# Layer norms that centre with one product by I - J/128 left in PSUM, and table products of the adaptive norms handed over by halves in another order

## The chip, the core and the metric

The kernel runs on one core of one Trainium2 chip. The core has a matrix engine (PE, with its weight loads shown apart as PEld), a vector engine (DVE), a scalar engine for functions such as square, logarithm and exponential (ACT), a fourth engine (POOL), and a queue that issues transfers (SP). Each runs its own list of instructions in order, and they meet at semaphores. SBUF is the working memory; PSUM is the memory that products are written to, here one tensor `ps` of eight banks with 512 float32 columns each.

The metric is the device time of one launch in microseconds (us). Three runs of the kernel before took 700.85, 702.45 and 705.65 us, a median of 702.45.

## The reference

The kernel computes one network on an input of 4 sequences with 256 positions and 128 features, 1024 tokens in all: an attention block, an adaptive-norm block with a quantised feed-forward, a differential attention, and a two-layer local transformer. The change lies in the layer norms: three in the adaptive-norm block and one in each of the two layers. Cut to these:

```python
def _ln(x, g, b):
    m = jnp.mean(x, axis=-1, keepdims=True)
    v = jnp.mean((x - m) ** 2, axis=-1, keepdims=True)
    return (x - m) * jax.lax.rsqrt(v + EPS) * g + b

h = _ln(x, pw_g[pathway_ids], pw_b[pathway_ids])          # tables, one row for each token
h = _ln(h, cp_g[compartment_ids], cp_b[compartment_ids])
t = _ln(x, tm_g[time_steps], tm_b[time_steps])
s = _ln(x, ms_g[scale_type], ms_b[scale_type])
cat = jnp.concatenate([w[0] * h, w[1] * t, w[2] * m, w[3] * n, w[4] * r, w[5] * s], axis=-1)
return _ln(jax.nn.silu(cat @ int_W1 + int_b1) @ int_W2 + int_b2, int_g, int_be)
...
# in each of two layers
h = (h - mu) / jnp.sqrt(var + 1e-05) * lg + lb
```

## The kernel before

**Layout.** Everything lies with the 128 features on the partitions and the 1024 tokens along the free axis, so a tensor of this size is 128x1024 float32. A product writes at most 512 columns, so each is made in two `halves`. In the trace one such float32 product of 128x512 is two MATMUL instructions; the listed order shows it as one row. The mean over features is a sum over partitions, so it is a product too: with `meanm`, a 128x128 matrix whose elements are all 1/128, which gives each partition the mean of its column.

**A layer norm** (`pe_norm`, `act_norm`, `dve_norm`; numbered by `u`: 0, 1, 2 in the adaptive block, 3 and 4 in the layers) runs through three engines, half by half:

1. PE: the mean of the source, into banks 0 and 1 (L485).
2. DVE: source minus mean, into `ln_c` in SBUF (L511).
3. ACT: square of `ln_c` into `ln_s` (L499).
4. PE: the mean of the squares, which is the variance, into banks 2 and 3 (L490).
5. ACT: loads the table of the logarithm (L494), takes the logarithm (L503), loads the table of the exponential, takes exp of minus one half of it (L506), which is the reciprocal of the deviation.
6. DVE: `ln_c` times that (L518).

**The adaptive block** (`pe_adaln`, `act_adaln`, `dve_adaln`). Gain and shift of a token are rows of a table. PE picks them with a product of the table with a one-hot matrix (L651): two halves for the gain into banks 4 and 5, two for the shift into banks 6 and 7, four products for each of the four tables, called 0 (`pw`) to 3 (`cp`). `modulate` on DVE multiplies by the gain (L709) and adds the shift (L710), 128x1024 each. Norm 0 (of `x1T`) gives `xn`; tables 0, 1 and 2 make `h1`, `tn` and `sn` of it. Norm 1 (of `h1`) gives `hn`, and table 3 makes `h2`. `join` on PE (L665) adds four products with parts of `int_W1`, of x1T, tn, sn and h2, two halves each, into banks 0 and 1; ACT takes Silu of the sum (L695), PE multiplies by `int_W2` into banks 2 and 3 (L684), ACT adds a bias (L699), and norm 2 ends the block. DVE then applies gain and shift of the norm (L721) and quantises the result in `dve_quant_ffn` (L831 to L837).

The order is written out by hand. On PE before the change: mean of norm 0, all of table 0, variance of norm 0; mean of norm 1, all of table 1, variance of norm 1, first joining pair, table 2, second pair, table 3, third and fourth pair. Each of tables 1 to 3 waits for the whole `modulate` before it, since they share banks 4 to 7.

**What stands before it.** `pe_bump` ends with the last of several `turn`s (L329, four transposes) and eight transposes of the attention's result into banks 0 and 1 (L344); DVE adds the input to them, which gives `x1T` (L473). The one-hot matrices are made by POOL long before (L640).

**What stands beside it.** POOL clears two large stacks for a later stage (`pool_clear_stacks`): a memset of 128x16384 bf16 (L958), started when norm 2 has been centred, a second one (L959), and a third (L961) behind them.

**Loads.** The constant matrices come in packs, one transfer each, issued by SP at the start; `meanm` lies in pack 2.

Of the kernel before, what the change touches and what calls it, by code (L numbers as in the profile page):

```python
# [15 lines left out]
ALU = mybir.AluOpType  # L16
# [3 lines left out]
P = 128  # L20
B, S = 4, 256
TOK = B * S
# [21 lines left out]
    [("ident", P), ("mean", P), ("small", 8), ("ones_row", P)],  # L44
# [32 lines left out]
def build_program(nc, packs, ids, tri, z_dram, zq_dram, qk_dram, max_dram, out):  # L77
    ctx = ExitStack()
    with ctx:
# [68 lines left out]
        meanm = w("mean")  # L148
# [111 lines left out]
        def pe_bump(pe):  # L260
# [218 lines left out]
        ln_c, ln_s, ln_n = at(0, TOK), at(TOK, TOK), at(2 * TOK, TOK)  # L479

        def pe_norm(pe, u, src, between=None, ready=None):
# [26 lines left out]
        def dve_norm(dve, u, src, dst, name, between=None):  # L508
# [133 lines left out]

        def pe_adaln(pe):
            def gather(i):

                name = TABLES[i]
                if i:
                    pe.wait_ge(*prepared((None, "h1_ready", "t_norm_ready", "s_norm_ready")[i]))
                for part in range(2):
                    for n in range(2):  # L650
                        last = mm(banks(4 + 2 * part)[:, halves[n]], w(name)[:, part * P:(part + 1) * P],  # L651
                                  onehot[name][:, halves[n]], start=True, stop=True)
                last.then_inc(sem("gathered"), 1)

            pe.wait_ge(sem("onehots"), 3)
            pe.wait_ge(*prepared("x1_ready"))
# [3 lines left out]
            def join(i):  # L660
# [3 lines left out]
                for n in range(2):  # L664
                    last = mm(banks(0)[:, halves[n]], wi, src[:, halves[n]], start=(i == 0), stop=(i == 3),  # L665
# [4 lines left out]
            pe_norm(pe, 0, x1T, lambda: gather(0))  # L670
            pe.wait_ge(*prepared("h1_ready"))
            pe_norm(pe, 1, h1, lambda: gather(1))
            pe.wait_ge(sem("ln_centred"), 4)
            join(0)
            gather(2)
            join(1)
            gather(3)
            join(2)
            join(3)
            for n in range(2):  # L680
                pe.wait_ge(sem("int_act"), 2 * n + 2)
                if n == 0:
                    pe.wait_ge(sem("ln_rstd"), 4)
                mm(banks(2)[:, halves[n]], w("int_W2"), zmid[:, halves[n]], start=True, stop=True).then_inc(sem("int_product2"), 1)  # L684
# [3 lines left out]
        def act_adaln(act):  # L688
# [5 lines left out]
            for b in range(B):  # L694
                act.activation(zmid[:, bat[b]], banks(0)[:, bat[b]], ACT.Silu,  # L695
                               bias=int_bias[:, b:b + 1]).then_inc(sem("int_act"), 1)
            for n in range(2):
                act.wait_ge(sem("int_product2"), n + 1)
                act.activation(z2[:, halves[n]], banks(2)[:, halves[n]], ACT.Identity,  # L699
# [3 lines left out]
        def dve_adaln(dve):  # L703
            link = chained(dve)
# [1320 lines left out]
```

## Time and profile before

| | us |
|---|---|
| median of the three runs | 702.45 |
| span of the profiled execution (the page gives no other time of it) | 701.3 |
| PE busy in the span | 490.7 (70%) |
| DVE busy | 411.3 (59%) |
| ACT busy | 279.1 (40%) |
| POOL busy | 197.3 (28%) |
| share of PE in the chain that ended last | 50% |
| share of DVE in it | 25% |
| share of ACT in it | 13% |

How to read it: one execution was recorded. Busy time of an engine is the time with an instruction on it; a busy engine is not always the one that is waited for. The chain that ended last is followed back from the last instruction: at each step to what released it, or to the instruction ahead of it on its engine. The granted clock of PE is given as a share of full speed: 1.00 is 2.4 GHz, 0.50 is 1.2 GHz.

### The profile page before, as it was taken

The numbers are of one execution on the slowest core, as the hardware profiler recorded it, in microseconds if no ns is written. First come the engines' busy times: TensorE is split into PE (matmuls) and PEld (weight loads), VectorE is DVE, ScalarE is ACT, GpSimd is POOL, SyncE is SP. The second block draws the span as 40 slices with busy tenths as digits, with TensorE's granted clock in tenths as the row PEclk, the third lists the DMA queues.
The fourth block names the chain that finished last, engine by engine and source line by source line (L and its number), as shares of the span: only waits on it lengthen the run. The fifth ranks groups of instructions, "written<-read, shape, count | busy, mean of one in ns | idle before, by whom it ended". The sixth has DMA issues, their size and how long they took to land.

```text
span 701.3 us, 7547 instructions
## 1 busy us (share of the span) xinstructions
PE 490.7 (70%) x2801; PEld 284.5 (41%) x2802; DVE 411.3 (59%) x640; ACT 279.1 (40%) x611; POOL 197.3 (28%) x96
## 2 busy tenths in 40 slices
PE   4984875871037225699402789989996899899967
PEld 4572322320013113355201754358852343488522
DVE  4327993436976327942599956656642566556423
ACT  0313993424020400178211017537725176387341
POOL 4520600009930000000297405414410064143200
PEclk9995999896568757799955799999998999999989
DMA  8007000000000575000000000000000000000000
GB/s 347 32 2 273 26 1 0 0 1 0 0 0 0 102 112 56 6 7 1 1 0 0 1 0 1 1 1 1 3 0 0 1 0 1 0 2 1 1 0 30
DMA packets 9338, 17.75 MB, mean 25 GB/s; under 512 B 2790, under 2 KB 7718, under 8 KB 8918
## 3 DMA queue, kind: packets, MB, share of 16 engines
q1 hardware_dynamic: 9302, 17.28, 9.4%
q8 instruction: 22, 0.36, 0.2%
q14 instruction: 14, 0.11, 0.1%
HBM read 14.92 MB, written 2.36 MB: 25 GB/s over the span
## 4 chain that ended last, share of the span: by engine, by line
PE 50%; DVE 25%; ACT 13%; DMA 6%; issue 4%; SPq 1%; POOL 0%; DVEq 0%; ACTq 0%
PE ps L1508 6%; ACT arena L372 5%; PE ps L1574 4%; PE ps L1538 3%; PE ps L1453 3%; PE ps L1462 3%; DMA qk_scratch<-arena 3%; PE ps L1522 3%; DVE sm L1204 3%; DMA arena<-qk_scratch 2%; DVE arena L1320 2%; PE ps L1444 2%; PE ps L651 2%; PE ps L1481 2%; PE ps L1558 2%
## 5 line engine op out<-in xcount | busy, mean ns | idle before, releaser
L1661 POOL TENSOR_TENSOR arena<-arena 128x1024 f32<-128x1024 f32 x16 | 37.7, 2359 | 88.0 <-DVE arena L1700 88.0
L1508 PE MATMUL ps<-arena 128*128 128x128 f32 (+1 forms) x256 | 53.5, 328 | 5.2 <-DVE arena L1712 3.9
L1099 ACT ACTIVATE arena<-ps 128x1024 f32<-128x1024 f32 x32 | 31.0, 1021 | 65.0 <-PE ps L1013 64.9
L1307 POOL TENSOR_TENSOR arena<-arena 128x1024 f32<-128x1024 f32 x5 | 15.1, 3031 | 147.4 <-ACT arena L1281 146.9
L1270 PE MATMUL ps<-pack_sb,arena 128*128 128x128 f32 x160 | 23.7, 321 | 40.3 <-DVE arena L1320 30.9
L1204 DVE TENSOR_REDUCE sm<-ps 128x8 f32<-128x2048 f32 (+1 forms) x19 | 35.8, 1945 | 24.8 <-PE ps L1053 24.8
L1053 PE MATMUL ps<-arena 128*128 128x256 bf16 x128 | 24.2, 354 | 37.3 <-DMA arena<-qk_scratch 28.8
L1732 DVE TENSOR_REDUCE sm<-ps 128x4 f32<-128x512 f32 (+1 forms) x32 | 26.4, 825 | 37.9 <-PE ps L1510 36.1
L1508 PEld LDWEIGHTS ps<-arena 128*128 128x128 f32 x256 | 38.5, 190 | 15.4 <-DVE arena L1712 6.1
L372 ACT ACTIVATE arena<-ps,sm 128x256 f32<-128x256 f32 x112 | 41.0, 919 | 9.4 <-PE ps L305 9.4
L1270 PEld LDWEIGHTS ps<-pack_sb,arena 128*128 128x128 f32 x160 | 23.1, 235 | 40.9 <-DVE arena L1320 31.2
L1641 ACT ACTIVATE l_probs<-ps,sm 128x128 f32<-128x128 f32 (+1 forms) x64 | 30.1, 483 | 16.8 <-DVE sm L1733 16.5
L1668 POOL TENSOR_TENSOR l_probs<-l_probs,sm 128x512 f32<-128x512 f32 (+1 forms) x16 | 20.0, 1253 | 50.9 <-DVE sm L1740 50.9
L1574 PE MATMUL ps<-arena,pack_sb 128*128 128x512 f32 x48 | 25.9, 706 | 11.5 <-DVE arena L1779 11.5
L1053 PEld LDWEIGHTS ps<-arena 128*128 128x128 bf16 x128 | 14.6, 123 | 46.3 <-issue 23.5
L1453 PE MATMUL ps<-arena,pack_sb 128*128 128x512 f32 x64 | 30.6, 598 | 3.2 <-DVE arena L1413 3.2
L1462 PE MATMUL ps<-arena,pack_sb 128*128 128x512 f32 x64 | 30.1, 592 | 0.0
L1510 PE MATMUL ps<-tri_sb,ident_bf 128*128 128x128 bf16 (+1 forms) x128 | 29.8, 232 | 0.0
L1599 ACT ACTIVATE arena<-ps 128x1024 f32<-128x1024 f32 x16 | 16.4, 1022 | 33.5 <-DVE arena L1695 28.1
L1538 PE MATMUL ps<-arena 128*64 128x128 f32 x384 | 28.0, 281 | 0.5 <-ACT arena L1623 0.5
L958 POOL MEMSET arena<- 128x16384 bf16 x1 | 13.8, 13751 | 44.8 <-DVE arena L511 44.8
L314 PE MATMUL ps<-arena 128*8 128x256 f32 x256 | 18.4, 408 | 9.2 <-DVE arena L435 9.0
(325 smaller groups left out, 1170.4 us busy)
## 6 DMA issues: line engine op xcount, KB each, us to landing
pack_sb<-pack SPq DMA_DIRECT2D x2, 2118.5 KB, 10.4
pack_sb<-pack SPq DMA_DIRECT2D x1, 1876.0 KB, 10.8
qk_scratch<-arena SPq DMA_DIRECT2D x4, 384.0 KB, 8.0
arena<-qk_scratch SPq DMA_DIRECT2D x4, 384.0 KB
arena<-qk_scratch SPq DMA_DIRECT2D x4, 256.0 KB
pack_sb<-pack SPq DMA_DIRECT2D x1, 1001.5 KB, 6.7
arena<-pack SPq DMA_DIRECT2D x1, 979.0 KB, 4.8
pack_sb<-pack SPq DMA_DIRECT2D x1, 836.5 KB, 12.1
```

The source lines that it names most:

```text
L372: act.activation(bump[h % 3][:, (2 * b + jt) * S:(2 * b + jt + 1) * S], zq_of(h, b), ACT.Abs, bias=zk_neg[:, (2 * b + jt) * H + h:(2 * b + ...
L1053: last = mm(ps[:, c:c + S], stacked(q_st, h + r, b * S + qt * P, P), stacked(k_st, h + r, b * S, S), start=True, stop=True)
L1099: act.activation(probs[u % 4], banks(2 * (u % 2)), ACT.Exp, scale=HD ** -0.5).then_inc(sem("probs_ready"), 1)
L1204: dve.tensor_reduce(nm[:, h:h + heads, 2 * b:2 * b + 2], banks(bank, heads).rearrange("p (r q k) -> p r q k", r=heads, q=2), AX.X, ALU.max ...
L1270: last = mm(banks(4)[:, tile[t]], g_av[eng][n % len(g_av[eng])][:, tile[t]], idt, start=(i == 0 and t % 4 == 0), stop=(i == len(G_SUMS) - ...
L1453: last = mm(banks(2 * (j % 2))[:, halves[n]], qkv[:, j * P:(j + 1) * P], hs[:, halves[n]], start=True, stop=True)
L1462: last = mm(banks(4)[:, halves[n]], rot, hs[:, halves[n]], start=True, stop=True)
L1508: mm(ps[:, o:o + n], q_l[h][:, tile[t]], k_l[h // 2][:, k0:k0 + n], start=True, stop=False, skip_group_check=True)
L1538: last = mm(ps[x * LD:(x + 1) * LD, (6 + u % 2) * BANK + pair * P:(6 + u % 2) * BANK + (pair + 1) * P], v_l[:, v0:v0 + LD], l_probsT[u % 2 ...
L1574: last = mm(banks(4 * (i % 2) + 2 * part)[:, halves[n]], w("w1", l)[:, (part * GT + i) * P:(part * GT + i + 1) * P], h2n[:, halves[n]], st ...
L1641: last = act.activation(l_probs[u % NL][:, (2 * i + 2) * P - n:(2 * i + 2) * P], ps[:, o:o + n], ACT.Exp, bias=l_bias[u % NL][:, i:i + 1], ...
L1661: pool.tensor_tensor(k_l[j % 4], k_l[j % 4], l_rot[j % 2], ALU.add).then_inc(sem("l_roped"), 1)
```

## The change

It has two parts.

**The centring.** A new constant `centre`, the identity minus 1/128 everywhere, stands in pack 2 behind `mean`. The first product of a norm is now made with it, so banks 0 and 1 hold the centred source itself. The subtraction on DVE and its buffer `ln_c` are gone: ACT squares straight from the banks, and DVE's last multiplication reads the centred value from the banks. The banks thus stay in use until that multiplication. For this reason `join` now adds up in banks 2 and 3, behind the logarithms of norm 1 (`ln_log`), and the product with `int_W2` goes to banks 0 and 1, behind `h2`. POOL's first memset waits for the second square of norm 2 where it waited for its second subtraction.

**The tables.** A table's products are handed over in two parts: `gathered` counts gain and shift apart, and a new semaphore `gain_applied` tells PE that the gain's banks have been read. The gain of tables 1 to 3 waits for that alone, the shift for the whole `modulate` before, as it did. Table 0's gain moves ahead of the eight transposes that end `pe_bump`, its shift right behind them. Table 1 moves behind the variance of norm 1. On DVE the `modulate` of table 1 comes before the last multiplication of norm 1, and stands no longer between norm 1's centring and it.

```diff
-    [("ident", P), ("mean", P), ("small", 8), ("ones_row", P)],
+    [("ident", P), ("mean", P), ("centre", P), ("small", 8), ("ones_row", P)],
...
             turn(H // 2 - 1)
+            pe.wait_ge(sem("onehots"), 3)
+            pe_gather(pe, 0, 0)
             pe.wait_ge(sem("ctx_ready"), H // 2)
             for t in range(NT):
                 nc.tensor.transpose(banks(0)[:, tile[t]], ctx_tok[:, tile[t]], idt).then_inc(sem("ctx_T"), 1)
+            pe_gather(pe, 0, 1)
...
-                mm(banks(0)[:, halves[n]], meanm, src[:, halves[n]], start=True, stop=True).then_inc(sem("ln_mean"), 1)
-            if between:
-                between()
+                mm(banks(0)[:, halves[n]], centre, src[:, halves[n]], start=True, stop=True).then_inc(sem("ln_centred"), 1)
...
-                act.activation(ln_s[:, halves[n]], ln_c[:, halves[n]], ACT.Square).then_inc(sem("ln_square"), 1)
+                act.activation(ln_s[:, halves[n]], banks(0)[:, halves[n]], ACT.Square).then_inc(sem("ln_square"), 1)
...
-            for n in range(2):
-                dve.wait_ge(sem("ln_mean"), 2 * u + n + 1)
-                dve.tensor_tensor(ln_c[:, halves[n]], src[:, halves[n]], banks(0)[:, halves[n]],
-                                  ALU.subtract).then_inc(sem("ln_centred"), 1)
-            if between:
-                between()
             for n in range(2):
                 dve.wait_ge(sem("ln_rstd"), 2 * u + n + 1)
-                dve.wait_ge(sem("ln_centred"), 2 * u + n + 1)
-                dve.tensor_tensor(dst[:, halves[n]], ln_c[:, halves[n]], ln_s[:, halves[n]],
+                dve.tensor_tensor(dst[:, halves[n]], banks(0)[:, halves[n]], ln_s[:, halves[n]],
                                   ALU.mult).then_inc(sem(name), 1)
...
+        def pe_gather(pe, i, part):
+
+            name = TABLES[i]
+            if i and part == 0:
+                pe.wait_ge(sem("gain_applied"), i)
+            if i and part == 1:
+                pe.wait_ge(*prepared((None, "h1_ready", "t_norm_ready", "s_norm_ready")[i]))
+            for n in range(2):
+                last = mm(banks(4 + 2 * part)[:, halves[n]], w(name)[:, part * P:(part + 1) * P],
+                          onehot[name][:, halves[n]], start=True, stop=True)
+            last.then_inc(sem("gathered"), 1)
...
-            pe_norm(pe, 0, x1T, lambda: gather(0))
+            pe.wait_ge(*prepared("x1_ready"))
+            pe_norm(pe, 0, x1T)
             pe.wait_ge(*prepared("h1_ready"))
-            pe_norm(pe, 1, h1, lambda: gather(1))
-            pe.wait_ge(sem("ln_centred"), 4)
+            pe_norm(pe, 1, h1)
+            pe_gather(pe, 1, 0)
+            pe_gather(pe, 1, 1)
+            pe.wait_ge(sem("ln_log"), 4)
             join(0)
-            gather(2)
+            pe_gather(pe, 2, 0)
+            pe_gather(pe, 2, 1)
             join(1)
-            gather(3)
+            pe_gather(pe, 3, 0)
+            pe_gather(pe, 3, 1)
             join(2)
             join(3)
...
-            pool.wait_ge(sem("ln_centred"), 6)
+            pool.wait_ge(sem("ln_square"), 6)
```

The order on PE from the last transposes of `pe_bump` to the first products behind norm 1, before: L344 are the transposes, L485 the means, L651 the table products, L490 the variances, L665 the first joining pair.

```order
L344 MATMUL ps<-pack_sb,arena 128x128 [waits ctx_ready]
L344 MATMUL ps<-pack_sb,arena 128x128 x7
L485 MATMUL ps<-x1T,pack_sb 128x512 [waits passed_dve,onehots]
L485 MATMUL ps<-x1T,pack_sb 128x512
L651 MATMUL ps<-arena,pack_sb 128x512 x4
L490 MATMUL ps<-arena,pack_sb 128x512 [waits ln_square] x2
L485 MATMUL ps<-arena,pack_sb 128x512 [waits passed_dve]
L485 MATMUL ps<-arena,pack_sb 128x512
L651 MATMUL ps<-arena,pack_sb 128x512 [waits passed_dve]
L651 MATMUL ps<-arena,pack_sb 128x512 x3
L490 MATMUL ps<-arena,pack_sb 128x512 [waits ln_square] x2
L665 MATMUL ps<-x1T,arena 128x512 [waits ln_centred]
```

And the same place after it, where the transposes are L346, the centring products L488, the table products L645 and the variances L491:

```order
L645 MATMUL ps<-arena,pack_sb 128x512 [waits onehots]
L645 MATMUL ps<-arena,pack_sb 128x512
L346 MATMUL ps<-pack_sb,arena 128x128 [waits ctx_ready]
L346 MATMUL ps<-pack_sb,arena 128x128 x7
L645 MATMUL ps<-arena,pack_sb 128x512 x2
L488 MATMUL ps<-x1T,pack_sb 128x512 [waits passed_dve]
L488 MATMUL ps<-x1T,pack_sb 128x512
L491 MATMUL ps<-arena,pack_sb 128x512 [waits ln_square] x2
L488 MATMUL ps<-arena,pack_sb 128x512 [waits passed_dve]
L488 MATMUL ps<-arena,pack_sb 128x512
L491 MATMUL ps<-arena,pack_sb 128x512 [waits ln_square] x2
L645 MATMUL ps<-arena,pack_sb 128x512 [waits gain_applied]
```

Table 0 stands around the transposes instead of inside norm 0, and nothing stands any more between the two products of a norm and its variance products.

The order on DVE from x1T to the `modulate` of table 2, before: L473 is x1T, L511 the subtraction, L518 the last multiplication of a norm, L709 and L710 gain and shift.

```order
L473 TENSOR_TENSOR x1T<-ps,pack_sb 128x1024 [waits ctx_T]
L511 TENSOR_TENSOR arena<-x1T,ps 128x512 [waits ln_mean] x2
L518 TENSOR_TENSOR arena<-arena 128x512 [waits ln_centred,ln_rstd] x2
L709 TENSOR_TENSOR arena<-ps,arena 128x1024 [waits gathered,xn_ready]
L710 TENSOR_TENSOR arena<-ps,arena 128x1024 [waits dve_chain]
L511 TENSOR_TENSOR arena<-arena,ps 128x512 [waits ln_mean] x2
L709 TENSOR_TENSOR arena<-ps,arena 128x1024 [waits gathered]
L710 TENSOR_TENSOR arena<-ps,arena 128x1024 [waits dve_chain]
L518 TENSOR_TENSOR arena<-arena 128x512 [waits ln_centred,ln_rstd] x2
L709 TENSOR_TENSOR arena<-ps,arena 128x1024 [waits gathered]
```

And after it, where the last multiplication of a norm is L512, and gain and shift are L706 and L709:

```order
L476 TENSOR_TENSOR x1T<-ps,pack_sb 128x1024 [waits ctx_T]
L512 TENSOR_TENSOR arena<-ps,arena 128x512 [waits ln_rstd] x2
L706 TENSOR_TENSOR arena<-ps,arena 128x1024 [waits gathered,xn_ready]
L709 TENSOR_TENSOR arena<-ps,arena 128x1024 [waits gathered,gain_applied]
L706 TENSOR_TENSOR arena<-ps,arena 128x1024 [waits gathered]
L709 TENSOR_TENSOR arena<-ps,arena 128x1024 [waits gathered,gain_applied]
L512 TENSOR_TENSOR arena<-ps,arena 128x512 [waits ln_rstd] x2
L706 TENSOR_TENSOR arena<-ps,arena 128x1024 [waits gathered]
```

Both pairs of subtractions are gone, the multiplications read `ps`, and each addition of a shift waits for its own part of `gathered`.

## Rows read from the trace of the kernel before

**Rows 1.** The page's first line: span and instructions.

```profile
span 701.3 us, 7547 instructions
```

**Rows 2.** The chain of waits, 105 to 173 us: start us, us, engine, tile, line.

```profile
110.51 1.24 DVE x1T L473
...
111.88 1.95 PE ps L485 x4
113.84 3.43 PE ps L651 x8
117.27 1.73 PE ps L490 x4
...
119.73 1.28 ACT L506
...
125.55 3.78 PE ps L485 x4
...
149.19 2.00 PE ps L665 x4
...
154.87 2.00 PE ps L485 x4
...
160.93 1.28 ACT L506
```

**Rows 3.** Timeline of PE, 107 to 113 us: start, us, instruction [idle before, releaser].

```profile
108.28 0.66 PE L329 MATMUL ps<-pack_sb,arena 128*128 128x128 f32 x4 [0.54 <-DVE arena L435]
109.38 1.09 PE L344 MATMUL ps<-pack_sb,arena 128*128 128x128 f32 x8 [0.45 <-DVE arena L443]
```

**Rows 4.** Timeline of all engines, 104 to 172 us, at norm 2.

```profile
156.89 0.69 DVE L511 TENSOR_TENSOR arena<-arena,ps 128x512 f32<-128x512 f32 x1 [0.17 <-PE ps L485]
...
157.61 0.63 ACT L499 ACTIVATE arena<-arena 128x512 f32<-128x512 f32 x1 [0.23 <-DVE arena L511]
157.63 13.75 POOL L958 MEMSET arena<- 128x16384 bf16 x1 [44.78 <-DVE arena L511]
```

**Rows 5.** Windows of PE at norm 1: us, PE busy, granted clock, DMA, GB/s.

```profile
123.00:124.00 1.00, 0.00 (x0) 0.83 0.00 0
...
125.50:126.50 1.00, 0.95 (x1) 0.50 0.00 0
...
130.00:130.50 0.50, 0.50 (x2) 0.52 0.00 0
130.50:131.00 0.50, 0.50 (x2) 1.00 0.00 0
```

**Rows 6.** Windows of PE at the products behind norm 4, same columns.

```profile
677.60:678.60 1.00, 0.97 (x1) 0.50 0.00 0
...
682.60:683.60 1.00, 1.00 (x2) 0.58 0.00 0
```

**Rows 7.** Single lines and groups: durations in ns, min/median/max, first and last start.

```profile
L511 DVE TENSOR_TENSOR arena<-arena,ps x8: 686/689/690, 127.7 to 669.4; 128x512 f32<-128x512 f32 x8
L499 ACT ACTIVATE arena<-arena x10: 629/629/631, 113.7 to 670.1; 128x512 f32<-128x512 f32 x10
L518 DVE TENSOR_TENSOR arena<-arena x10: 683/688/693, 121.7 to 676.0; 128x512 f32<-128x512 f32 x10
L503 ACT ACTIVATE arena<-ps,pack_sb 128x512 f32<-128x512 f32 x6 | 4.0, 683 | 3.8 <-PE ps L490 3.8
```

**Rows 8.** Timeline of all engines, 163 to 236 us, behind norm 2.

```profile
164.21 7.72 DVE L721 TENSOR_SCALAR arena<-arena,pack_sb 128x1024 f32<-128x1024 f32 x1
...
186.21 14.20 DVE L835 TENSOR_SCALAR c_hi<-arena 128x1024 bf16<-128x1024 f32 x1
```

**Rows 9.** Groups by form, DVE, 105 to 215 us: busy us, mean ns, idle before.

```profile
L845 DVE TENSOR_SCALAR arena<-arena,sm 128x1024 f32<-128x1024 f32 x3 | 2.2, 750 | 0.0
```

**Rows 10.** DMA issues: tile, count, KB each, median us to landing.

```profile
pack_sb<-pack SPq DMA_DIRECT2D x1, 196.0 KB, 6.8
```

**Rows 11.** Timeline of all engines, 0 to 30 us.

```profile
19.83 1.53 PE L547 MATMUL ps<-pack_sb 64*128 64x4 f32 x6
```

More of the change, by code:

```diff
@@ L473, in dve_bump_main, with pe_norm @@
             dve.tensor_tensor(x1T[:], banks(0), x_in, ALU.add).then_inc(sem("x1_ready"), 1)
-        ln_c, ln_s, ln_n = at(0, TOK), at(TOK, TOK), at(2 * TOK, TOK)
-        def pe_norm(pe, u, src, between=None, ready=None):
+        ln_s, ln_n = at(TOK, TOK), at(2 * TOK, TOK)
+        def pe_norm(pe, u, src, ready=None):
             for n in range(2):
@@ L641, in pool_onehots @@
                                    ALU.is_equal).then_inc(sem("onehots"), 1)
-        def pe_adaln(pe):
[L644 to L656, printed above, removed]
+        def pe_gather(pe, i, part):
[8 more added lines that the diff above has]
+            last.then_inc(sem("gathered"), 1)
+        def pe_adaln(pe):
             parts = [(int_mnr, x1T, None), (int_w[:, P:2 * P], tn, "t_norm_ready"),
@@ L664, in join @@
                 for n in range(2):
-                    last = mm(banks(0)[:, halves[n]], wi, src[:, halves[n]], start=(i == 0), stop=(i == 3),
+                    last = mm(banks(2)[:, halves[n]], wi, src[:, halves[n]], start=(i == 0), stop=(i == 3),
                               skip_group_check=True)
@@ L682, in pe_adaln @@
                 if n == 0:
-                    pe.wait_ge(sem("ln_rstd"), 4)
-                mm(banks(2)[:, halves[n]], w("int_W2"), zmid[:, halves[n]], start=True, stop=True).then_inc(sem("int_product2"), 1)
+                    pe.wait_ge(*prepared("h2_ready"))
+                mm(banks(0)[:, halves[n]], w("int_W2"), zmid[:, halves[n]], start=True, stop=True).then_inc(sem("int_product2"), 1)
             pe.wait_ge(sem("z2_ready"), 2)
@@ L694, in act_adaln @@
             for b in range(B):
-                act.activation(zmid[:, bat[b]], banks(0)[:, bat[b]], ACT.Silu,
+                act.activation(zmid[:, bat[b]], banks(2)[:, bat[b]], ACT.Silu,
                                bias=int_bias[:, b:b + 1]).then_inc(sem("int_act"), 1)
@@ L698, in act_adaln @@
                 act.wait_ge(sem("int_product2"), n + 1)
-                act.activation(z2[:, halves[n]], banks(2)[:, halves[n]], ACT.Identity,
+                act.activation(z2[:, halves[n]], banks(0)[:, halves[n]], ACT.Identity,
                                bias=w("int_b2")).then_inc(sem("z2_ready"), 1)
@@ L703, in dve_adaln @@
         def dve_adaln(dve):
-            link = chained(dve)
             def modulate(i, dst, src, name):
-                dve.wait_ge(sem("gathered"), i + 1)
-                link(dve.tensor_tensor(dst, banks(4), src, ALU.mult))
+                dve.wait_ge(sem("gathered"), 2 * i + 1)
+                dve.tensor_tensor(dst, banks(4), src, ALU.mult).then_inc(sem("gain_applied"), 1)
+                dve.wait_ge(sem("gain_applied"), i + 1)
+                dve.wait_ge(sem("gathered"), 2 * i + 2)
                 dve.tensor_tensor(dst, banks(6), dst, ALU.add).then_inc(sem(name), 1)
-            dve_norm(dve, 0, x1T, xn, "xn_ready")
+            dve_norm(dve, 0, xn, "xn_ready")
             dve.wait_ge(sem("xn_ready"), 2)
             modulate(0, h1, xn, "h1_ready")
-            dve_norm(dve, 1, h1, hn, "hn_ready", lambda: modulate(1, tn, xn, "t_norm_ready"))
+            modulate(1, tn, xn, "t_norm_ready")
+            dve_norm(dve, 1, hn, "hn_ready")
             modulate(2, sn, xn, "s_norm_ready")
@@ L718, in dve_adaln @@
             modulate(3, h2, hn, "h2_ready")
[L719 removed]
+            dve_norm(dve, 2, cT, "c_norm")
             dve.wait_ge(sem("c_norm"), 2)
@@ L1901, in tables @@
     got = {"cosq": cos * scale, "sinq": sin * scale * sign, "cosk": cos / scale, "sink": sin / scale * sign}
-    return {k: np.tile(v.T, (2, 1)).astype(np.float32) for k, v in got.items()}
+    centre = np.eye(P) - 1.0 / P
+    return {"centre": centre.astype(np.float32), **{k: np.tile(v.T, (2, 1)).astype(np.float32) for k, v in got.items()}}
 def kernel(**inputs):
```

7 lines of the change are left out of this document (3 added, 4 removed).

## The prediction, before the changed kernel ran

> **What bounds the kernel now.** Read the span first [rows 1], then the chain of waits from 110 to 161 us, where most of the change works [rows 2]. No engine is the bound there: the chain passes from PE to ACT to DVE and back, each waiting for the other's last result, so an operation taken out of it is worth its own length unless another wait then ends last. Three more views say where that holds: the timeline of PE at the last turns before the adaptive norms [rows 3], the timeline of norm 2 with its centring on DVE [rows 4], and the windows with the granted clock [rows 5, 6]. The last view is the timeline behind norm 2 [rows 8], in which neither PE nor ACT counts: DVE's tensor_scalar operations L721 and L835 last 7.72 and 14.20 us there, where one of the same shape takes 0.75 elsewhere [rows 9]. L721 ends at 171.94, 0.56 after POOL's first memset (157.63 + 13.75 = 171.38) [rows 4, 8]. The reader is to see that such a DVE operation waits for the memset to end.
>
> **Pack 2** grows by 128 columns, 64 KB beside its 196 KB. The 196 KB landed 6.8 us after their issue, so 64 more are at most 2.2 us [rows 10]. I take nothing: the first product that reads the packs behind it stands on PE at 19.83, behind other products [rows 11], and the loads were issued in the first microseconds. Without that cover 2.2 us would be lost.
>
> **Step 1, table 0 goes ahead of norm 0.** Four products of L651 took 3.43 us, so one is 0.86 us at the full clock and half a table 1.72 [rows 2]. The first half now stands between the last turn (four transposes from 108.28, all issued by about 108.75) and the eight transposes of L344, which started at 109.38 [rows 3]. They start at 108.75 + 0.1 + 1.72, about 110.55, which is 1.15 later, and x1T with them. The second half (1.72) lies beside the end of the transposes and beside x1T's addition on DVE (1.24), and sticks out by about 0.1. So norm 0's first product starts 1.27 later, at 113.15. Nothing else is queued on PE there, and ACT is idle.
>
> **Step 2, the centring.** In norm 2, which has no table in it, DVE started the second half's subtraction 2.02 us after the norm's first product (154.87), and ACT's square followed 0.72 behind that [rows 2, 4]. The square can now start where the subtraction did. The subtraction took 0.689 in every norm, the square 0.629 from SBUF. A square from PSUM is not in the trace: I bound it by 0.629 and by ACT's logarithm of a 128x512 piece from PSUM, 0.683, and take the latter, since it reads the same memory [rows 7]. The norm's last multiplication now takes its centred operand from PSUM: 0.688 with two SBUF inputs (L518), 0.689 with one from PSUM (L511), so nothing. A norm gets 0.72 - 0.055 = 0.66 shorter up to its table load, or 0.72 with the square at its lower bound.
>
> The Trainium skill speaks against the second of these (VectorE: DVE Perf Modes, section "The TRN2 errata"): by its cycle table a PSUM source costs VectorE 62 cycles more than SBUF, and ScalarE 52 fewer. The rows of L511 and L518 show no such difference on VectorE, and the logarithm against the square points the other way on ScalarE. By its figures a norm would gain about 0.70 (an estimate), and the sum below would be 0.1 larger.
>
> **Norm 0** took 119.73 - 111.88 = 7.85 us from its first product to ACT's second table load, because its variance products stood behind table 0's four. Norm 2 took 160.93 - 154.87 = 6.06 [rows 2]. Norm 0 will now take 6.06 - 0.66 = 5.40, and the load starts at 113.15 + 5.40 = 118.55, 1.18 earlier. From there to norm 1 nothing changes: its first product starts at 124.37 instead of 125.55.
>
> **Step 3, norm 1 to the joined product.** From there PE has 24 products, in the old order and the new: 2 centring, 2 variance, 12 table, 8 joining. They took 125.55 to 151.19 (149.19 + 2.00), 25.64 us [rows 2]. At the full clock they need 24 x 0.86 = 20.6. They start at the half clock: it reads 0.50 at the first product and comes back at 130.48 (0.52 over the half microsecond to 130.5, then 1.00), 4.9 us after the start, which costs half of that, 2.5 [rows 5]. With 0.27 for the last product's way out, 23.4; the other 2.3 were PE waiting for DVE between tables. In the new order a product is always ready. A gain half needs only that the multiplication before has read its banks; a shift half needs DVE's addition, and a joining pair (1.72) covers that (1.24 and about 0.3 of hand-over) with some 0.15 to spare. Norm 1's last multiplication, now queued on DVE behind tn's two operations, isn't needed until h2, about 6 us later, and the first joining pair's new wait, for both logarithms, ends while table products still run. So the joined product is ready at 124.37 + 23.4 = 147.75, **3.44 us earlier**. If the cover fails each time, 2.3 of it come back.
>
> **Step 4, norm 2 gives nothing.** POOL's first memset started behind the second subtraction, 2.76 us after norm 2's first product; now it starts behind the second square, 2.02 + 0.68 + 0.02 = 2.72 after it. The 0.66 that norm 2 saves brings L721 sooner to a memset that ends, counted from the norm's start, when it did. The 3.44 pass through whole, since the memsets start with the norm. Were the hold gone, 0.66 more would come out.
>
> **Step 5, the two layers' norms** (the last rows of L511 and L499 lie there [rows 7]) have the subtraction and the square on the chain and neither a table nor a memset beside them: 2 x 0.66 = 1.32. Should another wait end last there, nothing.
>
> **Sum:** 3.44 + 1.32 = 4.76 off the profiled execution's span of 701.3: 696.5. The page gives no other time of that execution; the median of the runs, 702.45, lies 1.15 above the span, and I take that as unchanged: **697.7 us**, 0.7% less. About 1% is what a measurement of this kernel can tell from no change.
>
> **The rivals.**
>
> *Norm 1 meets the full clock.* PE had no product from 119.0 (117.27 + 1.73) to 125.55, and the clock fell in the microsecond from 123 [rows 2, 5]. If it didn't fall, 2.5 more would be saved: 695.2, faster by 1.03%. It would need a shorter idle time, but norm 0's variance now ends at about 117.0 and norm 1 starts at 124.4: 7.4 us instead of 6.6. Chance 0.10.
>
> *The handovers don't hide.* PE's stalls ended on DVE's additions, and the same additions remain, with margins of 0.15 us against them. Then 2.3 of the 4.76 go: 2.5 saved, 700.0. Chance 0.15.
>
> *The other side: the clock stays low through the stream.* At its start variance products now wait for squares where table products stood. I see no gap: at the half clock the first square can start 2.1 us in (where L511's row starts, 127.7), the second 1.7 later, while the centring pair lasts 3.4 and each variance product 1.7. But another low start, under steady products, lasted 5.8 us (from 677.63, with 0.58 over the window to 683.6) [rows 6]. Each further low microsecond costs 0.5: after 9.5 of them the gain is gone, and low to the end the stream lasts 41.2 instead of 23.1, which gives 715.8. Chance 0.05.
>
> *The forecast itself:* 0.70.
>
> **How the numbers follow.** Bounds of the forecast's own terms: a low start of 5.8 costs 0.45; layer norms at nothing, 1.3; half of the handovers, 1.15. On the other side a low start of only 3.4, the centring pair's length, saves 0.75, and norm 2's saving with the lower squares 0.8. The runs before spread from 700.85 to 705.65, so 1 to 1.5 for a median comes on top. That makes 695.0 to 700.5 for the forecast alone; with the first rival below and the second above, and the third left out, 694.0 to 701.0. Faster by over 1% (under 695.4): the first rival and 0.05 of the forecast's lower end, 0.15. Slower by over 1%: the third, 0.05. The rest, 0.80, lies within 1%.
>
> **What would show it.** In the profile after: two table products ahead of the last transposes, and x1T about 1.15 us later; ACT's square starting straight behind norm 0's centring product; no PE stall over 0.3 us from norm 1 to the joined product, which ends near 147.75; L721 still held until the first memset ends, and all behind it 3.4 us earlier; norms 3 and 4 shorter by 0.66 each up to the second table load. A PE stall in front of a shift half, a square of over 0.75 us, or a low clock past 131 would prove the step that it belongs to wrong.

## The result, and the profile after

The changed kernel takes 697.06 us (median of 16 runs, 691.69 to 701.38), the kernel before in the same comparison 702.43 (16 runs, 698.12 to 706.51). The ratio is 0.9909, with an interval of 0.988 to 0.9939: 0.9% less time. The forecast was 697.7, within 694.0 to 701.0.

| | before | after |
|---|---|---|
| span of the profiled execution, us | 701.3 | 695.7 |
| PE busy, us | 490.7 | 488.9 |
| DVE busy, us | 411.3 | 405.1 |
| ACT busy, us | 279.1 | 278.1 |

Line numbers after: the centring product is L488, the square L500, the first table load L495, the variance L491, the logarithm L504, the second table load L507, the last multiplication L512, the table products L645, the joining pairs L658, gain and shift L706 and L709, the Silu of the joined product L693.

The chain of waits after, where [rows 2] showed it before (start us, us, engine, tile, line; x4 stands for two products):

```profile
108.26 0.66 PE ps L329 x4
108.92 1.72 PE ps L645 x4
110.64 0.87 PE ps L346 x8
111.51 1.72 PE ps L645 x4
...
114.98 0.60 ACT arena L500
...
118.26 1.28 ACT L507
...
124.08 3.48 PE ps L488 x4
127.57 1.81 PE ps L491 x4
...
143.11 3.45 PE ps L658 x8
...
146.58 0.85 ACT arena L693 x2
...
150.24 2.00 PE ps L488 x4
```

From 124.08 to 146.56 all eight rows are PE's (the first two and the last stand here), and each begins where the one ahead ends: PE waits for nobody between norm 1 and the joined product, which is ready 4.63 us earlier than the 151.19 of [rows 2]. Ahead of it the two halves of table 0 stand around the transposes L346, and the square L500 follows norm 0's centring product at once.

The timeline after, at x1T and norm 0 and then, in the place of [rows 4, 8], at norm 2 and behind it (start, us, engine, line, instruction, idle before and who ended it):

```profile
111.55 1.22 DVE L476 TENSOR_TENSOR x1T<-ps,pack_sb 128x1024 f32<-128x1024 f32 x1 [2.24 <-PE ps L346]
113.06 1.88 PE L488 MATMUL ps<-x1T,pack_sb 128*128 128x512 f32 x4
...
152.91 13.75 POOL L958 MEMSET arena<- 128x16384 bf16 x1 [39.02 <-ACT arena L500]
158.82 8.38 DVE L721 TENSOR_SCALAR arena<-arena,pack_sb 128x1024 f32<-128x1024 f32 x1
166.60 14.30 POOL L959 MEMSET arena<- 128x16384 bf16 x1
167.24 1.22 DVE L831 TENSOR_REDUCE sm<-arena 128x1 f32<-128x1024 f32 x1
...
170.87 10.58 DVE L834 TENSOR_SCALAR arena<-arena,sm 128x1024 f32<-128x1024 f32 x1
180.95 14.18 POOL L961 MEMSET arena<- 32x16384 bf16 x1
181.48 14.20 DVE L835 TENSOR_SCALAR c_hi<-arena 128x1024 bf16<-128x1024 f32 x1
195.72 1.23 DVE L837 SCALAR_TENSOR_TENSOR c_lo<-arena,c_hi 128x1024 bf16<-128x1024 f32 x1
```

L721 starts earlier and ends at 167.20, 0.54 after the first memset (152.91 + 13.75 = 166.66), as it ended 0.56 after it before. L834 ends 0.55 after the second memset and L835 0.55 after the third. So DVE meets all three, and c_lo starts 4.73 earlier than before (200.45). L831, a reduction that reads one SBUF tensor of the same size, takes 1.22 in the middle of the second memset and is not held.

Norm 3, of layer 0, in the chain after, and in the chain before (rows that were not shown yet):

```profile
523.39 1.14 PE ps L488 x2
...
527.84 1.28 ACT L507
```

```profile
526.76 1.14 PE ps L485 x2
527.92 0.70 DVE arena L511
...
531.96 1.28 ACT L506
```

From the product to the second table load the norm takes 4.45 after and 5.20 before. The subtraction is gone, and the square is shorter. Norm 4 reads the same: 4.44 and 5.20.

How the lead grew and shrank in the two profiled executions (after less before): joined product -4.63, c_lo -4.73, first `wo` product of layer 0 (L1558) 514.49 against 517.86, -3.37; norm 3's first `w1` product (L1574) 532.05 against 536.18, -4.13; norm 4's, 673.13, -4.50; end of the span -5.6. Between c_lo and L1558, where the change touches nothing, 1.36 were lost: 1.15 up to DVE's L850 (222.8 before), and 1.69 behind L1411 (413.4 before), with 1.48 won in between. At the second of these places the granted clock fell to 0.50 in the changed kernel's execution, from about 410.5 to 414, where it read 1.00 throughout before, and four products (L1453, L1462) took 5.4 us instead of 3.7. What won the 1.48 was not followed. Over the ten profiled executions of this study the whole stretch took between 316.4 and 322.7 us, so 1.36 is no more than it varies by.

### The profile page after: what moved, and what is told of

It is laid out like the page before. It is cut to its first block, busy times and chain, and to the rows that moved or that the text cites. A ratio compares the mean times of both kernels' runs of the same rounds, so it can differ in the third digit from the quotient of the medians.

```text
span 695.7 us, 7530 instructions
## 1 busy us (share of the span) xinstructions
PE 488.9 (70%) x2801; PEld 283.7 (41%) x2802; DVE 405.1 (58%) x630; ACT 278.1 (40%) x611; POOL 197.4 (28%) x96
## 4 chain that ended last, share of the span: by engine, by line
PE 50%; DVE 25%; ACT 13%; DMA 6%; issue 4%; SPq 1%; POOL 0%; DVEq 0%; ACTq 0%
PE ps L1508 6%; ACT arena L375 5%; PE ps L1574 4%; PE ps L1462 3%; PE ps L1538 3%; PE ps L1453 3%; DMA qk_scratch<-arena 3%; PE ps L1522 3%; DVE sm L1204 3%; DMA arena<-qk_scratch 2%; DVE arena L1320 2%; PE ps L1444 2%; PE ps L1481 2%; PE ps L1558 2%; DVE c_hi L835 2%
## 5 line engine op out<-in xcount | busy, mean ns | idle before, releaser
L1453 PE MATMUL ps<-arena,pack_sb 128*128 128x512 f32 x64 | 31.4, 611 | 3.2 <-DVE arena L1413 3.2
L1574 PE MATMUL ps<-arena,pack_sb 128*128 128x512 f32 x48 | 25.2, 688 | 11.4 <-DVE arena L1779 11.4
L1462 PE MATMUL ps<-arena,pack_sb 128*128 128x512 f32 x64 | 31.1, 609 | 0.0
L512 DVE TENSOR_TENSOR arena<-ps,arena 128x512 f32<-128x512 f32 x10 | 6.4, 685 | 33.4 <-ACT arena L507 33.4
```

Source lines behind the costliest of these rows:

```text
L1453: last = mm(banks(2 * (j % 2))[:, halves[n]], qkv[:, j * P:(j + 1) * P], hs[:, halves[n]], start=True, stop=True)
L1462: last = mm(banks(4)[:, halves[n]], rot, hs[:, halves[n]], start=True, stop=True)
L1574: last = mm(banks(4 * (i % 2) + 2 * part)[:, halves[n]], w("w1", l)[:, (part * GT + i) * P:(part * GT + i + 1) * P], h2n[:, halves[n]], st ...
```

## The experiments

Whole times first, against the kernel before, which was run beside them (median 703.19 for the first four, 705.39 for the others):

| kernel | median us | ratio, interval |
|---|---|---|
| e1_centre_only | 702.91 | 0.9989 [0.996, 1.0019] |
| e2_tables_only | 702.03 | 0.9965 [0.9942, 0.9988] |
| e3_table0_inside | 698.16 | 0.9918 [0.9884, 0.9952] |
| e4_whole_tables | 699.62 | 0.9934 [0.9908, 0.996] |
| e5_one_freed | 688.46 | none (4 runs, 678.91 to 695.46) |
| e6_all_freed | 666.5 | 0.946 [0.9427, 0.9493] |
| e7_warm_norm1 | 693.95 | 0.9864 [0.9826, 0.9902] |
| e8_warm_free | 662.12 | 0.9397 [0.9365, 0.9429] |

The effects of e1 to e4 are as small as the spread of runs, so they are read from landmarks in the traces. The last turn (L329) is the zero, since it starts anywhere from 105.0 to 108.7 us in these executions though the instructions ahead of it are the same (the last section says where they part). "Norm 1" is the start of its first product, "Silu" the start of the Silu of the joined product. The low clock is the time from norm 1's first product to the return of the full clock; each microsecond of it costs half of one.

| us | L329 at | L329 to norm 1 | norm 1 to Silu | low clock | L329 to Silu | against before |
|---|---|---|---|---|---|---|
| before | 108.28 | 17.27 | 25.66 | 4.93 | 42.93 | |
| after | 108.26 | 15.82 | 22.50 | 3.06 | 38.32 | -4.61 |
| e1 | 105.15 | 17.27 | 25.74 | 3.01 | 43.01 | +0.08 |
| e2 | 108.31 | 16.58 | 23.89 | 5.95 | 40.47 | -2.46 |
| e3 | 105.55 | 17.27 | 23.70 | 5.66 | 40.97 | -1.96 |
| e4 | 105.27 | 15.82 | 26.79 | 4.94 | 42.61 | -0.32 |
| e7 | 105.02 | 15.82 | 21.00 | 0 | 36.82 | -6.11 |

**e1: the centring alone.** The kernel before with the new first product, squares and last multiplications that read the banks, and the joining pairs in banks 2 and 3; the tables stay as they were.

```diff
-                mm(banks(0)[:, halves[n]], meanm, src[:, halves[n]], start=True, stop=True).then_inc(sem("ln_mean"), 1)
+                mm(banks(0)[:, halves[n]], centre, src[:, halves[n]], start=True, stop=True).then_inc(sem("ln_centred"), 1)
...
-            for n in range(2):
-                dve.wait_ge(sem("ln_mean"), 2 * u + n + 1)
-                dve.tensor_tensor(ln_c[:, halves[n]], src[:, halves[n]], banks(0)[:, halves[n]],
-                                  ALU.subtract).then_inc(sem("ln_centred"), 1)
...
-            pe.wait_ge(sem("ln_centred"), 4)
+            pe.wait_ge(sem("ln_log"), 4)
             join(0)
```

> The kernel before with the centring product alone (squares and last multiplications read the banks, joining pairs in banks 2 and 3 behind norm 1's logarithms); the tables keep their old order and handover. Theory A, the chain: norm 0 gains nothing, since its variance products still stand behind table 0 on PE; the first joining pair waits about 0.75 us for norm 1's second logarithm, so the joined product is ready near 151.9 us instead of 151.2; norms 3 and 4 are each about 0.75 shorter. In all about 0.9 us less than before (0.1%). Theory B, every norm pays its shorter centring wherever it stands: joined product near 150.4, and 2.4 us less in all.

The chain of e1 (line numbers of before, but table products L646, first joining pair L660):

```profile
108.75 1.96 PE ps L485 x4
110.71 3.43 PE ps L646 x8
...
116.60 1.28 ACT L506
...
129.31 1.73 PE ps L490 x4
...
131.80 1.98 PE ps L660 x4
```

Norm 0 takes 116.60 - 108.75 = 7.85 to its second table load, to the hundredth what it took in [rows 2]: table 0's 3.43 stand between centring and variance, and nothing that ACT or DVE saves there is on the path. The joining pair now waits for the logarithms: 131.80 - 131.04 = 0.76 of stall. That only +0.08 shows up is the clock, which came back 1.92 us sooner after the start than before (0.96 saved); the 0.28 that are then still to be explained were not followed. The layers' norms give 0.76 each, as in the changed kernel. In the whole time the centring alone can't be told from nothing.

**e2: the tables alone.** The changed kernel with `mean`, the subtraction on DVE and `ln_c` put back.

```diff
-                mm(banks(0)[:, halves[n]], centre, src[:, halves[n]], start=True, stop=True).then_inc(sem("ln_centred"), 1)
+                mm(banks(0)[:, halves[n]], meanm, src[:, halves[n]], start=True, stop=True).then_inc(sem("ln_mean"), 1)
...
+            for n in range(2):
+                dve.wait_ge(sem("ln_mean"), 2 * u + n + 1)
+                dve.tensor_tensor(ln_c[:, halves[n]], src[:, halves[n]], banks(0)[:, halves[n]],
+                                  ALU.subtract).then_inc(sem("ln_centred"), 1)
```

> The changed kernel with the subtraction on DVE put back in all norms (and the old banks); table order and halves as changed. Theory A: the table order carries the adaptive block; norm 0 is about 0.85 us longer than in the changed kernel, norm 1 starts near 124.9 us, the joined product is ready near 147.4 (146.6 in the changed kernel, 151.2 before), and norms 3 and 4 gain nothing. About 3.8 us less than before. Theory B, the halves only help because the centring is gone from DVE: joined product near 150, about 1 us less than before.

From the chain of e2:

```profile
124.89 3.78 PE ps L488 x4
...
148.78 0.85 ACT arena L700 x2
```

Norm 1 starts 0.76 later than in the changed kernel (16.58 against 15.82), the length of the subtraction and of the longer square. The joined product is ready at 148.76, not near 147.4 as expected: the low clock lasted 2.89 longer than in the changed kernel, which is 1.4. Without the clock's part (half the difference of the low times to before's) the three kernels read +1.04 for e1, -2.97 for e2 and -3.67 for both together. So four fifths of what is won ahead of norm 2 come from the tables, the centring adds 0.70 once table 0 is out of norm 0, and without the tables it costs 1.04, of which 0.76 are e1's stall. The layers' norms gain nothing here.

**e3: table 0 back inside norm 0.** Everything else as in the changed kernel.

```diff
             turn(H // 2 - 1)
-            pe.wait_ge(sem("onehots"), 3)
-            pe_gather(pe, 0, 0)
...
-            pe_gather(pe, 0, 1)
...
-            pe_norm(pe, 0, x1T)
+            pe_norm(pe, 0, x1T, lambda: [pe_gather(pe, 0, p) for p in range(2)])
```

> The changed kernel with table 0 put back between norm 0's centring and its variance products. Theory A (step 1): x1T comes 1.0 to 1.2 us earlier than in the changed kernel, near 111.75, but the variance products then stand behind four table products, so norm 1 starts near 125.5 instead of 124.1 and the joined product is ready about 1.45 us later, near 148.0. Theory B, moving table 0 is neutral, since it costs x1T what norm 0 wins: 146.6.

Norm 1 starts 1.45 later than in the changed kernel, just where e1 and the kernel before start it. At the Silu it is 2.65 later; the other 1.20 go with the low clock, which lasts 2.60 longer (half of it is 1.3). So step 1 is worth 1.45 beside the centring; without it, e2 has table 0 ahead too and wins 0.69.

**e4: the tables handed over whole.** The order of the changed kernel, but a gain waits for the whole `modulate` before it, and DVE for the whole table.

```diff
             if i and part == 0:
-                pe.wait_ge(sem("gain_applied"), i)
-            if i and part == 1:
                 pe.wait_ge(*prepared((None, "h1_ready", "t_norm_ready", "s_norm_ready")[i]))
...
-                dve.wait_ge(sem("gathered"), 2 * i + 1)
+                dve.wait_ge(sem("gathered"), 2 * i + 2)
```

> The changed kernel in its new order, but a table is handed over whole: its gain waits for the whole modulation before it, and DVE waits for both parts. Theory A (step 3, the cover): PE stalls about 1.05 us ahead of table 2, ahead of table 3 and ahead of the last joining pair, so the joined product is ready about 3.2 to 3.5 us later, near 150. Theory B, the order alone brings the gain: no stalls over 0.3 us, joined product near 146.6.

PE in the timeline of e4 (the bracket holds PE's idle time and what ended it; table products L643, joining pairs L656, shift L707):

```profile
130.50 1.88 PE L656 MATMUL ps<-x1T,arena 128*128 128x512 f32 x4
133.24 3.70 PE L643 MATMUL ps<-arena,pack_sb 128*128 128x512 f32 x8 [0.86 <-DVE arena L707]
...
139.51 3.70 PE L643 MATMUL ps<-arena,pack_sb 128*128 128x512 f32 x8 [0.86 <-DVE arena L707]
...
145.86 1.99 PE L656 MATMUL ps<-arena 128*128 128x512 f32 x4 [0.93 <-DVE arena L707]
```

Three stalls have come back, each ended by a shift on DVE: two DVE operations (2.5 with their hand-over) against the joining pair's 1.72. Counted from where the next product could have started they cost 1.02, 1.02 and 1.09, 3.1 together, and the low clock lasted 1.88 longer (0.94): 4.1 of the 4.29 by which norm 1 to Silu is longer than in the changed kernel. The halves are what keeps PE going, not the order: with whole tables and nearly the same low clock, this stretch is 1.13 longer than in the kernel before, which stalled at two places. Whether the halves would do as much in the old order was not run. The whole time of e4 does not follow its landmarks: -0.32 at the Silu, -0.10 at the memset and 2 x 0.76 make 1.9 less than before, the interval says 2.8 to 6.5 less. Where the rest comes from stays open; which of two start places an execution takes (last section) is worth 3 us, and how often the runs of either kernel took which is not on record. For e1, e2, e3 and e7 the same sum (1.5, 2.5, 3.6 and 7.7 less) lies in the interval.

**e5 and e6: what holds DVE beside the memsets.** In e5, L721 has its two per-partition operands rewritten as one per-partition operand and one broadcast tensor, so that it reads two tensors. In e6 every tensor_scalar of 128x1024 and the one of 128x4, from L721 to the end of the quantised feed-forward, are rewritten in that way or as a tensor_tensor (those of 128x1 stay); the computation is the same.

```diff
-            dve.tensor_scalar(cT, cT, w("int_g"), w("int_be"), ALU.mult, ALU.add).then_inc(sem("c_ready"), 1)
+            dve.scalar_tensor_tensor(cT, cT, w("int_g"), rep(w("int_be"), [P, TOK]), ALU.mult, ALU.add).then_inc(sem("c_ready"), 1)
```

> The changed kernel with one operation in another form: the gain and shift behind norm 2 (L721), which lasted 8.4 us beside the first memset, is made with a tensor as its second input instead of a column, the kind that ran 0.69 us beside that memset in norm 2. Theory A (step 4, DVE's one-tensor operations wait until the running memset ends, two-tensor ones do not): L721 takes about 1.25; L833 and L834 then wait for the first memset and c_hi for the second instead of the third, ending near 181.5 instead of 195.7; 13 to 14 us less than the changed kernel. Theory B, any DVE operation of this size on SBUF waits for the memset: no change. Theory C, one operation gets through between two memsets: the waits move down the list, c_hi still ends behind the third memset, no change.

The timeline of e5:

```profile
152.73 13.75 POOL L958 MEMSET arena<- 128x16384 bf16 x1 [38.91 <-ACT arena L500]
158.65 1.28 DVE L721 SCALAR_TENSOR_TENSOR arena<-arena,pack_sb 128x1024 f32<-128x1024 f32 x1
163.45 3.06 DVE L833 TENSOR_SCALAR sm<-sm 128x4 f32<-128x4 f32 x1
163.59 3.45 DVE L834 TENSOR_SCALAR arena<-arena,sm 128x1024 f32<-128x1024 f32 x1
166.42 14.31 POOL L959 MEMSET arena<- 128x16384 bf16 x1
167.07 14.20 DVE L835 TENSOR_SCALAR c_hi<-arena 128x1024 bf16<-128x1024 f32 x1
181.31 1.23 DVE L837 SCALAR_TENSOR_TENSOR c_lo<-arena,c_hi 128x1024 bf16<-128x1024 f32 x1
```

L721 takes 1.28 in the middle of the memset that held it for 8.38. The first memset now holds the next tensor_scalar, L833, a tiny one, and L834, which the second held in the changed kernel; L835 is held by the second, so DVE meets two memsets and no third one: c_lo is 14.4 us earlier, and the span of 681.7 is 14.0 shorter. The four whole times spread over 16.6 us from run to run. An operation that slips between two memsets in one run and not in another would explain that; it is not shown, since only one execution was profiled.

> As the run before, with all of DVE's one-tensor operations from norm 2 to the end of the quantised feed-forward given a tensor as second input. Theory A: none waits for a memset; c_lo ends near 168.8 us instead of 197.0; the roundings of the hidden layer cost 1.24 instead of 0.7 each, 1 to 2 us of which show; 26 to 27 us less than the changed kernel, a span near 669. Theory B or C: little or no change.

The timeline of e6:

```profile
153.68 13.75 POOL L959 MEMSET arena<- 128x16384 bf16 x1 [39.32 <-ACT arena L500]
159.59 1.28 DVE L721 SCALAR_TENSOR_TENSOR arena<-arena,pack_sb 128x1024 f32<-128x1024 f32 x1
...
167.05 1.23 DVE L838 SCALAR_TENSOR_TENSOR c_lo<-arena,c_hi 128x1024 bf16<-128x1024 f32 x1
```

No operation of DVE up to c_lo is held any more (behind it the third memset meets one tensor_scalar that was left as it was, L1162, 128x512: 1.07 us beside it and 0.41 behind it), and c_lo starts at 167.05 instead of 195.72, ahead of the second memset (167.37); counted from norm 2's first product (151.00 and 150.24) it is 29.4 earlier. The kernel takes 5.4% less than before. The span is 666.0, 29.7 below the changed kernel's, where 26 to 27 were expected: the price that was expected for the slower roundings does not show in it, and why was not followed. The memsets don't pay for it: 13.75, 13.75 and 13.74, where the second and third took 14.30 and 14.18 in the changed kernel, with a DVE operation that had been held getting through in their first 0.6 us.

**e7 and e8: the clock at norm 1, and both together.** In e7, PE repeats six products whose result nobody reads (the mean of half of x1T, into a bank that is free there) between norm 0's logarithms and norm 1. In e8 this stands on e6, and the same six stand behind the layers' norms.

```diff
             pe_norm(pe, 0, x1T)
+            pe.wait_ge(sem("ln_log"), 2)
+            for _ in range(6):
+                mm(banks(2)[:, halves[0]], meanm, x1T[:, halves[0]], start=True, stop=True)
```

> The changed kernel with six more products on PE (128x512, results not used) in its idle time before norm 1, behind norm 0's logarithms, from about 118.3 to 123.5 us. Theory A (step 3, the low start costs half its length): the clock is at 1.00 when norm 1 starts near 124.1, and the joined product is ready 1.5 us earlier, near 145.0; the stream then has no stall. Theory B, at the full clock the stream waits for squares, logarithms or DVE instead: less than 0.5 us. In all 1.5 us less than the changed kernel, apart from what the clock does later.

The windows of PE at norm 1's start, of the changed kernel and of e7 (us, PE busy, granted clock, DMA):

```profile
120.00:121.00 1.00, 0.00 (x0) 0.66 0.00 0
...
126.40:127.40 1.00, 1.00 (x2) 0.63 0.00 0
127.40:127.90 0.50, 0.50 (x3) 1.00 0.00 0
```

```profile
119.84:120.84 1.00, 0.64 (x3) 1.00 0.00 0
120.84:122.84 2.00, 2.00 (x5) 1.00 0.00 0
```

In the changed kernel the clock fell within the idle microsecond from 120, PE took up work at 124.08 at half of 2.4 GHz, and the full clock was back at 127.14. In e7 it reads 1.00 through the start of norm 1, which starts as long after L329 as it did (15.82), and norm 1 to Silu takes 21.00 instead of 22.50: half of the 3.06 low microseconds, 1.5.

```diff
             pe_norm(pe, 3 + l, h2s, ready=lambda n: pe.wait_ge(sem("h2s_ready"), 2 * l + n + 1))
+            for _ in range(6):
+                mm(banks(6)[:, halves[0]], meanm, h2s[:, halves[0]], start=True, stop=True)
```

> The changed kernel with both: all of DVE's operations beside the memsets in the two-tensor form, and six unused products in PE's idle time before norm 1 and behind the variance products of norms 3 and 4. If the two effects are apart: 26.5 less for the first, 1.5 for norm 1, 2 to 2.9 for each of norms 3 and 4 (half the low start of 3.9 and 5.8 us behind them): a span near 663 to 664. If the products behind norms 3 and 4 delay the next ones or the clock falls all the same: near 668.

e8 is the fastest kernel here: 662.12 us, 6.0% less than before and some 4 us less than e6; its span of 660.2 is below the 663 to 664 that were expected. The clock reads 1.00 from the first of the products behind norms 3 and 4. The 12 `w1` products (24 rows) behind norm 3 in its timeline (L1580), against 12.89 in the chain of the changed kernel (L1574 at 532.05):

```profile
500.64 10.57 PE L1580 MATMUL ps<-arena,pack_sb 128*128 128x512 f32 x24 [0.57 <-DVE arena L1785]
```

## Why the prediction was right or wrong, by its own steps

The time came out 0.6 us below the forecast, inside its range, and on the side of the 1% line where the forecast put it; the interval, 0.6 to 1.2% less, reaches over that line. That it came so close is partly luck: by the landmarks below, the profiled execution won 6.25 us with the change and not 4.76, and 0.93 of that is a shorter low clock, which differs from execution to execution.

**Step 1 holds.** x1T was to come 1.15 later and came 1.04 later (111.55); norm 0's first product was forecast at 113.15 and stands at 113.06 in the timeline. e3 gives the worth of the step: 1.45.

**Step 2: right mechanism, one term mis-sized.** The square from PSUM was taken at the logarithm's 0.683; the group of L500 has it at 597 ns, less than its 629 from SBUF [rows 7]. So a norm gains 0.76, not 0.66. What failed is the choice of the row, by memory alone. The logarithm reads a bias column from `pack_sb` beside its PSUM tensor, the square does not. The trace before had both kinds at this size: a Copy from PSUM without a second operand (L1611) took 0.597, the square's time to the nanosecond, and an Identity with a bias column (L699) 0.688, like the logarithm. So neither the function nor the memory made the 0.05, but the second operand; and 0.629, taken as the lower bound, was not one.

```profile
L1611 ACT ACTIVATE arena<-ps 128x512 f32<-128x512 f32 x4 | 2.4, 597 | 3.0 <-PE ps L1444 3.0
L699 ACT ACTIVATE arena<-ps,pack_sb 128x512 f32<-128x512 f32 x2 | 1.4, 688 | 0.7 <-PE ps L684 0.7
```

The square and the norm's last multiplication in the trace after:

```profile
L500 ACT ACTIVATE arena<-ps x10: 597/597/598, 114.1 to 665.6; 128x512 f32<-128x512 f32 x10
L512 DVE TENSOR_TENSOR arena<-ps,arena x10: 681/682/692, 120.2 to 671.5; 128x512 f32<-128x512 f32 x10
```

The Trainium skill's table (VectorE: DVE Perf Modes, section "The TRN2 errata") was right for ScalarE in direction: 52 cycles fewer would be 43 ns as an estimate, and 32 were measured. For VectorE it does not show: 62 cycles more for a PSUM source are not there in L512's 682 against L518's 688 from two SBUF inputs.

**Norm 0.** Its second table load was forecast at 118.55 and starts at 118.26, norm 1 at 124.37 and 124.08: 0.09 of the 0.29 are step 1's, 0.10 the square's, and 0.10 the centring pair's: the second square starts 1.92 after the pair's start here, 2.02 in norm 2.

**Step 3: right mechanism, the low clock mis-sized.** PE does not stall, as forecast, and e4 shows what the halves cover. The joined product came at 146.56 instead of 147.75. Of the 1.19, 0.29 came with norm 1's start, and the other 0.90 are the clock: the prediction kept the 4.9 low microseconds of the kernel before, here it was 3.06, and half of the difference is 0.93. No run shows this as an effect of the change: e4, e5 and e6, whose work is the same up to norm 1's first products, had 4.9, 2.8 and 3.7. Without the clock the changed kernel gains 3.67 up to the Silu where 3.44 was forecast.

**Step 4 holds.** The first memset starts 2.67 after norm 2's first product (forecast 2.72), and L721 ends when it lets go. e6 confirms the hold as the cause, and prices it far above the 0.66 that the prediction named: three holds in a row cost 29.4 us, counted from norm 2's first product. The prediction saw L721 and L835 and asked only what norm 2 could gain by them.

**Step 5: right, with step 2's term.** 0.76 a norm, as measured in both the changed kernel and e1, and nothing in e2.

**The sum** was 4.76 for the execution, which came out 5.6 shorter. By the landmarks: 4.63 + 0.10 (memset) + 2 x 0.76 = 6.25, of which 0.65 were given back elsewhere: 1.36 lost up to L1558 and 0.4 in norm 3's `w1` products, 1.1 won in norm 4's. The change has no instruction at these three places, and the last two are the clock again: low for 4.69 us behind norm 3 against 3.90 before, and for 3.55 against 5.81 behind norm 4, half of which is 0.40 lost and 1.13 won.

**The rivals.** "Norm 1 meets the full clock" did not happen; its idle time is as long as forecast, and e7, which fills it, shows a price of 1.5 for the 3.06 low microseconds, where 2.5 was taken for 4.9. "The handovers don't hide" did not happen; e4 is that rival made real, at 3.1 instead of 2.3, since three places stall there. "The clock stays low" did not happen; the longest low start was 5.95 (e2), which costs 1.4 against the changed kernel and lies just above the 5.8 of [rows 6] that bounded the range.

## What to carry to other kernels

An operation taken out of one engine's chain pays only where no other engine's queue covers it: the centring gave nothing in norm 0 until the table left it, nothing in norm 2, where the memset covered its 0.76, and 0.76 in each layer norm. Handing a table over in the parts in which it is read (gain, shift) let PE run on without another buffer; check that the work between two hand-overs is longer than the one DVE operation that it must cover. When a row has to stand in for an operation that is not in the trace, match all of its operands, not only the memory. And when an operation lasts ten times what its shape takes elsewhere, ask first what holds it: here that was worth five times the whole change.

## What the runs showed of the hardware that was not expected

- **The form of a DVE operation decides whether a memset on POOL holds it.** tensor_scalar on SBUF is held until the memset ends: 8.38, 10.58 and 14.20 us for 128x1024, 3.06 even for 128x4 (e5); those of 128x1 run on, at 0.15. scalar_tensor_tensor and tensor_tensor with two SBUF inputs are not held: 1.28 and 1.23 us in the middle of a memset (e5, e6). Nor is a reduction that reads one SBUF tensor of 128x1024 (L831, 1.22), so the number of inputs alone does not decide. The Trainium skill (SBUF — State Buffer, section "Who interferes with whom") says that tensor_scalar may take the port pair shared with GpSimd, the later one being blocked for the whole instruction, while two SBUF inputs contend only with a GpSimd instruction that reads SBUF. The traces agree on both.
- **ScalarE's second operand costs more than the memory it reads.** At 128x512, an operation on PSUM took 0.597 us without a bias column (Copy, Square) and 0.674 to 0.688 with one (logarithm, Identity); Square took 0.629 from SBUF.
- **The clock's low time after the same work differs from execution to execution**: from norm 1's first product on, 2.8 us (e5), 3.1 (after), 3.7 (e6) and 4.9 (e4) in kernels that do the same up to there, and up to 5.95 (e2) in the others. From 2.8 to 5.95 is 1.6 us of time. A few products that nobody reads, put in the idle time ahead, kept it at 2.4 GHz (e7).
- **The last turn ahead of the adaptive norms starts at one of two places**, at 105.0 to 105.6 or 108.2 to 108.7 us, in executions that have the same instructions ahead of it. They part at PE's first products, between 20 and 28 us: in the five late executions the four MATMUL instructions of L204 take 3.77 or 3.78 us, in the five early ones 1.98 to 2.38, and the difference is still there at L329. The granted clock reads 1.00 in both there, so what makes the products slow is not shown. Whoever compares traces should count from a landmark behind it. L204 in the changed kernel (late) and in e4 (early):

```profile
22.67 3.78 PE L204 MATMUL ps<-arena,pack_sb 30*128 30x512 f32 x4
```

```profile
21.70 1.98 PE L204 MATMUL ps<-arena,pack_sb 30*128 30x512 f32 x4
```
